# Moving each slot's transposes ahead of its jobs, with a new start, a new last step and new schedule tables, in a fused two-layer graph kernel

**Profile.** One profiled execution on the slowest core, in us unless ns is written; L12 is line 12 of the kernel. 1 busy time (PEld: TensorE's weight loads), 2 busy tenths in 40 slices (PEclk: granted clock), 3 DMA queues, 4 the chain that ended last, 5 costly groups with the idle time before them and its releaser, 6 DMA issues.

```text
span 1537.6 us, 29666 instructions
## 1 busy us (share of the span) xinstructions
PE 1482.1 (96%) x10120; PEld 1125.8 (73%) x10120; DVE 1275.4 (83%) x3876; ACT 1081.0 (70%) x2430; POOL 344.6 (22%) x322
## 2 busy tenths in 40 slices
PE   7889999999999999999999999999999999999986
PEld 5567777777777777777777777777777777777765
DVE  5977988889888897988889888897988889888854
ACT  4868667686667868677686667867677686667733
POOL 1013212131131313212131131313212131131301
PEclk9999999999999999999999999999999999999999
DMA  4211111110102111111110102111010110100100
GB/s 153 71 39 34 37 49 29 58 42 29 47 25 71 29 47 40 35 51 29 57 42 29 46 26 70 30 51 36 31 55 29 57 43 29 44 28 26 31 15 14
DMA packets 45204, 65.35 MB, mean 42 GB/s; under 512 B 3584, under 2 KB 23680, under 8 KB 45056
## 3 DMA queue, kind: packets, MB, share of 16 engines
q1 hardware_dynamic: 45056, 63.46, 13.6%
HBM read 55.06 MB, written 8.39 MB: 41 GB/s over the span
## 4 chain that ended last, share of the span: by engine, by line
PE 46%; DVE 23%; ACT 15%; issue 14%; DMA 1%; POOL 0%; SPq 0%; ACTq 0%; DVEq 0%; POOLq 0%
PE job_bank L511 9%; DVE probs L989 7%; PE turned_bank L706 7%; PE job_bank L513 7%; PE job_bank L512 7%; PE score_bank L696 7%; PE out_bank L732 6%; ACT probs L875 4%; ACT edge L835 3%; ACT turned L883 2%; ACT x L850 2%; DVE y L1096 2%; DVE y L1090 2%; DVE hop L1085 2%; DVE stats L1100 1%
## 5 line engine op out<-in xcount | busy, mean ns | idle before, releaser
L972 DVE CUSTOM_DVE_ANT_0 probs<-score_bank,column_bias,row_neg_scale 128x512 f32<-128x512 f32 x512 | 381.6, 745 | 101.4 <-issue 98.7
L875 ACT ACTIVATE probs<-probs,exp_bias 128x512 f32<-128x512 f32 x512 | 372.1, 727 | 122.9 <-DVE exp_bias L972 120.9
L883 ACT ACTIVATE turned<-turned_bank 128x512 f32<-128x512 f32 x512 | 306.3, 598 | 209.7 <-PE turned_bank L706 209.7
L989 DVE SCALAR_TENSOR_TENSOR probs<-probs,row_inv,edge_row 128x512 f32<-128x512 f32 x512 | 422.6, 826 | 0.0
L706 PE MATMUL turned_bank<-ident,probs 128*128 128x128 f32 x2048 | 287.4, 274 | 16.5 <-ACT turned L883 16.0
L706 PEld LDWEIGHTS turned_bank<-ident,probs 128*128 128x128 f32 x2048 | 237.7, 141 | 55.8 <-issue 21.9
L1173 POOL TENSOR_TENSOR edge_row<-edge_row,adj_row 128x512 f32<-128x512 f32 x64 | 85.0, 1329 | 572.1 <-ACT edge_row L827 572.1
L732 PE MATMUL out_bank<-turned,value 128*64 128x256 f32 x1536 | 187.0, 385 | 0.5 <-DVE head_lo L1007 0.5
L511 PE MATMUL job_bank<-hop_hi,edge_hi 128*128 128x258 f32 (+1 forms) x480 | 141.0, 294 | 5.9 <-DVE k_lo L1007 5.5
L732 PEld LDWEIGHTS out_bank<-turned,value 128*64 128x64 f32 x1536 | 101.6, 136 | 58.3 <-issue 15.8
L696 PE MATMUL score_bank<-k_hi,q_hi 64*128 64x512 f32 x512 | 127.9, 497 | 8.1 <-DVE k_lo L1007 5.2
(11 more groups left out here) (184 smaller groups left out, 3040.1 us busy)
## 6 DMA issues: line engine op xcount, KB each, us to landing
adj_row<-in_adj_dram SPq DMA_DIRECT2D x16, 1024.0 KB, 6.4
adj_t<-in_adj_t_dram SPq DMA_DIRECT2D x64, 256.0 KB, 2.6
x_turned<-in_x_t_dram SPq DMA_DIRECT2D x16, 512.0 KB, 4.5
mix<-in_x_dram SPq DMA_DIRECT2D x16, 512.0 KB, 3.8
out_dram<-y SPq DMA_DIRECT2D x15, 512.0 KB, 3.2
adj_t<-in_L_gnn_W_qkv_dram SPq DMA_DIRECT2D x2, 512.0 KB, 5.7
mask_in<-in_nodemask_dram SPq DMA_DIRECT2D x16, 64.0 KB, 3.6
edge<-in_L_gnn_W_qkv_dram SPq DMA_DIRECT2D x1, 512.0 KB, 7.7
```

The source lines that it names most:

```text
L875: nc.scalar.activation(half, half, ACT.Exp, bias=exp_bias[:, u % 2:u % 2 + 1], scale=-1.0, accum_out=row_sum[:, i:i + 1]).then_inc(exp_wri ...
L883: nc.scalar.activation(turned[:, u % 2, :, i * P:(i + 1) * P], turned_bank[u % 2][:, :].rearrange("p (j i) -> p j i", j=NT), ACT.Copy).the ...
L972: nc.vector.tensor_tensor_reduce(out=unit_probs(s, u), in0=unit_scores(s, u)[:, :], in1=column_bias[:, :], scale=row_neg_scale[:, i:i + 1] ...
L989: nc.vector.scalar_tensor_tensor(out=unit_probs(s - back, u), in0=unit_probs(s - back, u), scalar=row_inv[:, i:i + 1], in1=edge_row[:, til ...
```

**Starting point.**

| what | before |
|---|---|
| time, median of 3 | 1542.64 us (1541.88 to 1543.32) |
| the profiled execution, its own time | 1539.33 us |
| its span | 1537.6 us |
| TensorE busy | 1482.1 us (96%) |
| VectorE busy | 1275.4 us (83%) |
| ScalarE busy | 1081.0 us (70%) |
| GpSimd busy | 344.6 us (22%) |
| TensorE busy, 0 to 15, 15 to 30, 30 to 45, 45 to 60 us | 8.75, 10.80, 14.20, 12.80 us |
| granted clock in the same stretches | 1.00, 0.77, 1.00, 1.00 |
| TensorE busy, 60 to 80, 80 to 110 us | 17.80, 26.10 us |
| TensorE busy, 1460 to 1480, 1480 to 1500, 1500 to 1520, 1520 to 1538 us | 16.02, 17.10, 16.65, 6.98 us |
| DMA, mean rate over the span | 42 GB/s |

**Reference program.**

```python
# layer 0: 8 heads of 64
dots = einsum('bhid,bhjd->bhij', q, k) * scale
attn = softmax(where(m2, dots, -big)) * LA + LG * adj + LD * exp(-dist)
x = layernorm(x + einsum('bhij,bhjd->bhid', attn, v) @ W_out + b_out)
# layer 1: a graph attention, used as the transition of 3 hops
Xw = X @ Wv + bv
alpha = A * exp(leaky_relu(sj + si + ab[0], 0.2))
transition = alpha / (sum(alpha, -1) + 1e-12)
for k in range(3):
    H = H + Xk @ Wk[k] + bk[k]
    Xk = transition @ Xk
x = layernorm(x + relu(H))
```

**Change tried.**

- On TensorE the turn of a slot stands directly behind the score pair, ahead of the slot's jobs; before, it stood behind them. On ScalarE the copy of the turned bank stands ahead of the jobs as well.
- The sum of the hop biases leaves the preparation of the weights on VectorE and goes to slot 2 of the first step; the masks of the first graph go the other way, into the preparing step.
- TensorE makes nine matmuls whose result nobody reads between the preparing step and the first.
- In the last step `weigh` lags by 5 slots where it lagged by 7, and the last diffusion finishes one row tile after another; before, it made the first half of the sum of all four row tiles and then the second half.
- All tables of jobs and of their followers are written anew.

```diff
 NEXT_JOBS = [
-    (27.75, "query", 0), (28.65, "key", 0)]
+    (27.75, "query", 0), (28.4, "key", 0)]
...
 FIRST_JOBS = [
-    (0, "query", 1), (1, "value", 0), (2, "att_product", 0), (2.5, "value", 1), (2.75, "key", 1),
-    (4, "value", 2), (6.5, "value", 3), (7.5, "query", 2), (9.25, "key", 2), (16.5, "query", 3), (20, "key", 3),
-    (26.25, "query", 0), (30.9, "key", 0)]
+    (0, "query", 1), (2.25, "value", 0), (3.5, "value", 1), (4, "key", 1), (4.75, "att_product", 0),
+    (5.25, "value", 2), (7, "value", 3), (12.25, "query", 2), (13.75, "key", 2), (14, "query", 3),
+    (19.25, "key", 3), (27.65, "query", 0), (29.4, "key", 0)]
...
 LAST_JOBS = [
-    (5, "out_product", 0), (6, "out_product", 1), (10.5, "x1_transpose", 0), (12.5, "x1_transpose", 1),
-    (13.75, "hop12", 0), (14.25, "hop0", 0), (15.25, "hop0", 1), (15.5, "hop0", 2), (15.5, "hop0", 3),
-    (16.75, "source_score", 0), (18, "hop12", 1), (18.75, "hop12", 2), (23, "hop12", 3), (23.5, "diffuse2", 0),
...
+    (3, "out_product", 0), (6.25, "out_product", 1), (9.75, "x1_transpose", 0), (10.5, "x1_transpose", 1),
+    (10.5, "hop0", 0), (11.5, "hop0", 1), (11.75, "hop0", 2), (11.75, "hop0", 3), (13.75, "hop12", 0),
+    (14.75, "source_score", 0), (15.25, "hop12", 1), (20.75, "hop12", 2), (21, "hop12", 3),
...
+LAST_WEIGH_LAG = 5
+BIAS_SLOT = 2
+AHEAD = 9
...
-                    split_ready(plan, s, "hop1_split", 0)
                     for i in range(NT):
-                        for j in (0, 1):
-                            diffuse_pair(banks[i], i, j, width, False)
-                    split_ready(plan, s, "hop1_split", 1)
-                    for i in range(NT):
-                        for j in (2, 3):
+                        for j in range(NT):
+                            if i == 0 and j % 2 == 0:
+                                split_ready(plan, s, "hop1_split", j // 2)
                             last = diffuse_pair(banks[i], i, j, width, j == NT - 1)
                         last.then_inc(job_done.sem, 1)
...
             def step(s, plan):
                 for slot in SLOTS:
-                    if plan.unit(slot, WEIGH_LAG) and (slot - WEIGH_LAG) % NT == NT - 1:
-                        back, u = plan.unit(slot, WEIGH_LAG)
+                    lag = LAST_WEIGH_LAG if plan.last else WEIGH_LAG
+                    if plan.unit(slot, lag) and (slot - lag) % NT == NT - 1:
+                        back, u = plan.unit(slot, lag)
                         weigh(s, plan, back, u // (2 * NT), u // NT % 2)
                     if plan.layer0 and slot % 2 == 0:
                         score_pair(s, plan, slot)
+                    if plan.unit(slot, TURN_LAG):
+                        turn(s, *plan.unit(slot, TURN_LAG))
                     for name, index in plan.slots[slot]:
                         job(plan, s, name, index)
-                    if plan.unit(slot, TURN_LAG):
-                        turn(s, *plan.unit(slot, TURN_LAG))
 
             step(-1, BEFORE)
+            keep_clock(AHEAD)
             step(0, FIRST)
...
                         exponent(s, *plan.unit(slot, 1))
+                    if plan.unit(slot, TURN_LAG + 1):
+                        take_turned(s, *plan.unit(slot, TURN_LAG + 1))
                     for name, index in plan.taken[slot]:
                         job(plan, s, name, index)
-                    if plan.unit(slot, TURN_LAG + 1):
-                        take_turned(s, *plan.unit(slot, TURN_LAG + 1))
                     for name, index in plan.side[slot]:
                         job(plan, s, name, index)
...
+
+            def sum_biases():
+
                 dve.wait_ge(bk_loaded, 16)
...
                     if plan is BEFORE and slot == WEIGHTS_SLOT:
                         split_weights()
+                        mask_columns(0)
+                        mask_rows_of(0)
+                    if plan is FIRST and slot == BIAS_SLOT:
+                        sum_biases()
                     if plan.layer0:
-                        if slot == 0:
+                        if slot == 0 and plan is not FIRST:
                             mask_columns(s)
                             mask_rows_of(s)
                         negated_scores(s, slot)
```

More of the change, by code:

```diff
@@ L25 @@
 LAYER0_JOBS = [
-    (0.25, "value", 0), (0.5, "value", 1), (2, "value", 2), (4, "query", 1), (5, "value", 3), (6.5, "key", 1),
-    (8, "query", 2), (8.5, "key", 2), (20.5, "query", 3), (22.25, "key", 3)]
+    (0, "value", 0), (0, "value", 1), (2.75, "value", 2), (4.5, "query", 1), (6.25, "key", 1), (7, "value", 3),
+    (8.5, "query", 2), (8.75, "key", 2), (21.5, "query", 3), (22, "key", 3)]
 LAYER1_JOBS = [
[5 rows of a table removed]
[5 rows of a table added]
 NEXT_JOBS = [
-    (27.75, "query", 0), (28.65, "key", 0)]
+    (27.75, "query", 0), (28.4, "key", 0)]
@@ L39 @@
 LAYER0_SIDE = [
-    (0, "edge_exp", 2), (3, "edge_sum", 2), (4, "edge_mask", 2), (5, "edge_exp", 3), (5, "edge_mask", 3),
-    (6, "edge_sum", 3), (13, "keep_value", 0), (16, "head_split", 0), (23, "head_split", 1),
+    (0, "edge_exp", 2), (3, "edge_exp", 3), (3, "edge_mask", 2), (5, "edge_sum", 2), (6, "edge_mask", 3),
+    (8, "edge_sum", 3), (9, "keep_value", 0), (16, "head_split", 0), (23, "head_split", 1),
     (29, "head_split", 2)]
 NEXT_SIDE = [
-    (23, "x_split", 0), (24, "x_split", 1), (27, "edge_sum", 0), (28, "edge_exp", 0), (28, "edge_sum", 1),
@@ L45 @@
-    (30, "edge_exp", 1), (30, "edge_mask", 0), (31, "edge_mask", 1)]
+    (23, "x_split", 0), (23, "edge_sum", 0), (24, "x_split", 1), (28, "edge_exp", 0), (30, "edge_exp", 1),
+    (31, "edge_sum", 1), (31, "edge_mask", 0), (31, "edge_mask", 1)]
 LAYER1_SIDE = [
     (5, "head_split", 3), (7, "stats0", 0), (7, "stats0", 1), (8, "moments0", 0), (10, "normalize0", 0),
-    (17, "edge_score", 0), (17, "alpha_exp", 0), (18, "edge_score", 1), (18, "edge_score", 2),
-    (18, "edge_score", 3), (18, "alpha_exp", 1), (19, "alpha_split", 0), (19, "alpha_split", 1),
@@ L50 @@
-    (20, "alpha_exp", 2), (20, "alpha_exp", 3), (21, "alpha_split", 2), (22, "alpha_split", 3),
+    (17, "edge_score", 0), (17, "edge_score", 1), (17, "edge_score", 2), (17, "alpha_exp", 0),
+    (18, "alpha_exp", 1), (18, "edge_score", 3), (18, "alpha_exp", 2), (18, "alpha_exp", 3),
+    (20, "alpha_split", 0), (20, "alpha_split", 1), (21, "alpha_split", 2), (22, "alpha_split", 3),
     (25, "hop1_split", 0), (25, "hop1_split", 1), (28, "moments1", 0), (31, "normalize1", 0)]
 FIRST_JOBS = [
-    (0, "query", 1), (1, "value", 0), (2, "att_product", 0), (2.5, "value", 1), (2.75, "key", 1),
@@ L55 @@
-    (4, "value", 2), (6.5, "value", 3), (7.5, "query", 2), (9.25, "key", 2), (16.5, "query", 3), (20, "key", 3),
-    (26.25, "query", 0), (30.9, "key", 0)]
+    (0, "query", 1), (2.25, "value", 0), (3.5, "value", 1), (4, "key", 1), (4.75, "att_product", 0),
+    (5.25, "value", 2), (7, "value", 3), (12.25, "query", 2), (13.75, "key", 2), (14, "query", 3),
+    (19.25, "key", 3), (27.65, "query", 0), (29.4, "key", 0)]
 FIRST_SIDE = [
-    (1, "edge_exp", 2), (2, "edge_exp", 3), (3, "setup_hop12", 0), (3, "edge_mask", 2), (4, "setup_hop12", 1),
@@ L59 @@
[L59 to L63, removed]
-LAST_JOBS = [
[5 rows of a table removed]
-LAST_SIDE = [
[L73 to L77, removed]
+    (0, "setup_hop12", 0), (0, "setup_hop12", 1), (2, "edge_exp", 2), (3, "edge_mask", 2), (6, "edge_sum", 2),
@@ new lines @@
+    (6, "edge_exp", 3), (6, "edge_sum", 3), (7, "edge_mask", 3), (7, "setup_out", 0), (10, "setup_hop0", 0),
+    (11, "setup_out", 1), (12, "setup_out", 2), (12, "setup_hop0", 1), (14, "head_split", 0),
+    (16, "keep_value", 0), (18, "edge_sum", 0), (20, "x_split", 0), (21, "head_split", 1), (23, "edge_sum", 1),
+    (25, "x_split", 1), (27, "edge_exp", 0), (28, "edge_mask", 0), (29, "head_split", 2), (29, "setup_out", 3),
+    (30, "edge_exp", 1), (31, "edge_mask", 1)]
+LAST_JOBS = [
[5 rows of a table added]
+LAST_SIDE = [
+    (2, "head_half", 0), (6, "stats0", 0), (6, "head_half", 1), (9, "stats0", 1), (9, "moments0", 0),
+    (9, "normalize0", 0), (11, "edge_score", 0), (13, "edge_score", 1), (13, "alpha_exp", 0),
+    (16, "alpha_split", 0), (17, "alpha_exp", 1), (17, "edge_score", 2), (17, "edge_score", 3),
+    (18, "alpha_exp", 2), (19, "alpha_split", 1), (19, "alpha_exp", 3), (20, "alpha_split", 2),
+    (22, "alpha_split", 3), (23, "hop1_split", 0), (25, "hop1_split", 1), (30, "moments1", 0),
```

**Predicted.** TensorE was taken to bound the steady steps, VectorE and latency the start. Start 5, middle 1.5 and end 3.3 us sum to 9.8 us, from 1542.6 to 1533 us, range 1525 to 1541; faster 0.87, same 0.07, slower 0.06.

**Effect.** The edit saved 1.4% of the run time.

| | before | after |
|---|---|---|
| time, median | 1542.8 us (1541.88 to 1543.32, 4 runs) | 1521.9 us (1520.15 to 1522.74, 4 runs) |
| ratio, 95% interval | | 0.9863 (0.9848 to 0.9878) |
| span of the profiled execution | 1537.6 us | 1518.4 us |
| TensorE busy | 1482.1 us | 1472.7 us |
| VectorE busy | 1275.4 us | 1255.4 us |

A forecast was written before the change was run, and what follows sets the result against it.

The forecast's parts named there:

- The steady steps: Between 240 and 1440 us, TensorE busy 1186.47 of 1200 us: a new order wins at most 13.5 us, forecast 1.5.
- The waits of the turn: Middle: the turn's wait for ScalarE's copy, 6.3 us over 13 steps; turn and copy both come sooner.
- The strongest way to the other side: Earlier turns and job banks wait on ScalarE in 14 steps: 28 us lost against 8 won, 1562 us; slower 0.06.
- The start: Before the steady steps: moving the bias sum, idle matmuls holding the clock and a later value job win 5 us.
- The end: Last diffusion row by row wins 1.8 us, earlier weighted sum, its neighbours and edge scores 1.5: together 3.3 us.
- The weighted sum that was moved ahead: At the end: the 2.83 us weighted sum and neighbours move ahead, edge scores come sooner, together 1.5 us won.

**Why the prediction was wrong.**

The forecast was 1533 us, from 1525 to 1541; measured were 1521.9 us, from 1542.8. The main cause of the 20.9 us is that the turn stands directly behind the score pair, with ScalarE's copy of it ahead of ScalarE's jobs. That edit alone, on the old tables, took the kernel from 1541.1 to 1525.5 us; everything else of the change, without it in the steps of both layers, left it at 1539.8 us. Two things add up in it. A score pair hands over to a turn 0.05 us cheaper than to a job, at 15 pairs of each step, which is about 10 us over the 14 steady steps that the traces share. And the earlier copy keeps TensorE from giving that back as waits: with all turns ahead but the copies left behind, the 14 steps won 6.9 us and the kernel took 1538.6 us; with the copies ahead too, they won 17.9 us. One transpose of the four, moved alone, made each handover as cheap, but without the copies TensorE's idle time rose by 3.9 us and the kernel took 1540.0 us. The turns ahead also end a wait for a job bank, once a step, of 5.2 us together.

**The steady steps, forecast 1.5 us, measured 13.5 us. This step failed.** The prediction said that TensorE was busy for 1186.47 of 1200 us, so that a new order there "can win at most 13.5 us", and took a small part of that. It read busy time as fixed work, and so put the price of a handover from one kind of matmul to another at nothing. Over 14 steps the busy time fell by 10.7 us and the idle time by only 2.8 us. What a matmul costs here depends on what runs ahead of it, and that was to be read from the kernel before: in its timeline the job's first product starts 0.33 us behind the last score pair and the second 0.33 us behind the first, where the steady pace of such products is 0.233 us. The Trainium skill bears on this: Perfetto Trace Analysis, in Identifying the Most-Contended Engine, holds that the busy share of matmuls is not a good measure of how close the kernel is to its limit, since matmuls are pipelined. This case agrees; the busy share of the 14 steps was 98.9% before and 99.1% after, with 13.5 us gone in between.

**The waits of the turn, taken as unchanged.** They grew a little (6.8 to 9.4 us over the 14 steps). The prediction called the copy's move an even trade ("so does that copy") and gave it no price; it is worth 11.0 us of the 14 steps. The strongest way to the other side, turns that catch ScalarE with the bank unread and cost 28 us, did not come, but its mechanism is real: with the copies left behind, that wait is 16.4 us instead of 9.4.

**The start, forecast 5 us, measured 5.0 us.** The mechanism held in the trace: without the bias sum the first scores came 2.4 us sooner (forecast 3), VectorE's first score tile 1.7 us (forecast 2.5), and the third 3.3 us; with the idle matmuls and the new table the granted clock from 15 to 30 us went from 0.77 to 1.00. It is 0.77 there in all seven traces with the old start and 0.92 to 1.00 in the four with the new one. That the sum fits so well is partly luck, as the length of the start differs from trace to trace of nearly the same work by a few us: 118.7 to 123.5 in the four with the new start, and 126.3 to 131.3 in the seven with the old one, of which the kernel before has the shortest. The bias sum, the idle matmuls and the new table of the first step were not taken apart.

**The end, forecast 3.3 us, measured 0.7 us in the two traces. This term was sized too large, as far as one trace of each can tell.** Finishing the last diffusion row by row was to win 1.8 us and won about 0.4: from VectorE's last step of the diffusion ahead to its last sum it is 9.5 us before and 9.1 after. The forecast assumed that the two halves of its operand come as before and at full clock. In the kernel after, the first half of its operand is split before the last two row tiles of the diffusion ahead of it; TensorE then waits 1.91 us for the second half and runs at a granted clock of 0.79 from 1503 to 1511 us, its first products 0.21 us apart where they were 0.12 apart before. VectorE saw its first row 20.3 us sooner in absolute time (1525.97 to 1505.72) and its last one (the sum with x1) only 19.2 us sooner (1530.4 to 1511.2), so the lead of the first row was spent by those behind it, which had to wait for TensorE. The weighted sum that was moved ahead found its operand missing and waited 4.1 us. No run isolated these, they are read from the trace.

**The new tables** were taken as part of the gain. In the 14 steps they cost: with turn and copy ahead, 1275.7 us with the old tables and 1280.1 with the new ones. The kernel as a whole is still 3.6 us faster with them and the new start and end (1525.5 to 1521.9), so start and end together earn that back; which of them does was not measured.

What stays open: why the two parts of the change win more together (20.9 us) than apart (15.6 us for turns and copies alone, 1.4 us for the rest alone), that is, why the new tables need the turn ahead so much more than the old ones did (with turns behind, their 14 steps are 6.2 us longer than before), and which wait each of the earlier copies removes. No run moved the copies ahead and left the turns behind, so what the copies are worth by themselves is not shown.

**What to carry to other kernels.**

On a TensorE that shows 99% busy, compare the starts of successive matmuls with their steady pace at every change of kind; each place where the pace breaks is a price that an order of the same work may lower. Here a single transpose of 128 columns between a row-tiled score pair and a full-array product was enough to save 0.04 to 0.05 us. When an instruction is moved ahead on one engine, move what frees its buffer on the next engine with it, and test the two apart. Split a trace at marks that both kernels share, and compare stretches of the same clock: here the move of turns and copies won 17.9 us in the steady steps and lost some us outside them. With the turns ahead in the slots without a score pair the steady steps won 3.3 us, and the total did not show it (1542.9 us against 1542.4).

**What the hardware showed.**

A pair of 64-row matmuls that hands over to a full-array product costs about 0.20 us above the steady pace: from the last pair to the next start it is 0.33 us, where pairs stand 0.23 apart, and the first product takes 0.33 instead of 0.233. A turn in that place pays most of it too: it starts 0.32 us behind the pair. But the whole turn then costs 0.39 us where it costs 0.44 behind a job. The weight loads show the gap; in the timeline of the kernel before

```profile
420.36 0.19 PEld L696 LDWEIGHTS score_bank<-k_hi,q_lo 64*128 64x128 f32 x2
420.91 0.19 PEld L511 LDWEIGHTS job_bank<-w_hi,x_hi 128*128 128x128 f32 x1 [0.36 <-issue]
421.02 0.19 PEld L512 LDWEIGHTS job_bank<-w_lo,x_hi 128*128 128x128 f32 x1
```

the job's first load starts 0.36 us after the engine's last load ended and with its own matmul (420.92), while the second (421.02, its matmul at 421.25) runs under the product ahead of it. In the kernel after, a turn stands in between:

```profile
412.50 0.42 PEld L706 LDWEIGHTS turned_bank<-ident,probs 128*128 128x128 f32 x4 [0.36 <-issue]
412.89 0.19 PEld L514 LDWEIGHTS job_bank<-w_hi,x_hi 128*128 128x128 f32 x1
```

Its loads meet that gap, and the job's first load runs under the turn's last transpose (412.89, its matmul at 412.92). The Trainium skill, in TensorE: Matmul & The Clock Gate, The mechanism, says that a weight load is pulled ahead of running matmuls where its row group does not conflict with theirs, or where it goes to the background buffer. The trace shows loads pulled ahead both under score pairs (420.36, its matmuls at 420.59) and under full-array products (421.02). At the handover, where the new load takes in the rows of both matmuls of the pair, it is not pulled ahead. Why it is not is not shown here.
